# A ring of PSUM bank pairs with a hidden product after every segment, and rows without pads, in a two-layer convolution kernel

## What was changed

PSUM becomes one tensor `banks` of eight banks, used as a ring of four pairs. A round has eight segments: two updates, conv1's second half of block n-2, conv2's second half of n-3, conv0's second half of n, two updates, conv2's first half of n-2, conv0's first half of n+1, conv1's first half of n-1. Each segment fills one pair, and behind each stands one hidden product, which fills the two pairs after it. `emptied` and `before_segment` hold PE's waits for pairs to be emptied. The rows have no pads: the centre tap comes first and covers the whole bank, the two others write and read two runs of 255 columns. x, xr and the output are loaded and stored in halves; `hid` is a ring of five tiles; ACT alone copies y and makes c1; one DVE instruction instead of two makes half of the output; c1 is turned with four DMAs a half instead of six. POOL clears four tiles instead of nine, adds the bias in four pieces instead of two, and conv0's first half waits for its own weights and data only. Around the build, the host layout of xs, xr and out changes to halves without pads.

```diff
-TAPS = 3
-RING = 3
-COPIES = 12
+TAPS = (1, 0, 2)
+HIDS = 8 * BLOCKS
+HID_RING = 5
+X1_RING = 3
+def seg_pair(i):
+    return (1 - i) % 4
...
-        x_sb = sbuf("x_sb", [P, 2, DUOS, SIDE * WP])
+        x_sb = [sbuf(f"x_sb{q}", [P, DUOS, COLS]) for q in range(2)]
-        hid = [sbuf(f"hid{i}", [P, DUOS, COLS]) for i in range(2 * STRIPES)]
+        hid = [sbuf(f"hid{i}", [P, DUOS, COLS]) for i in range(HID_RING)]
-        even = psum("even")
-        odd = psum("odd")
+        banks = ctx.enter_context(nc.psum_tensor("banks", [P, 8, COLS], f32))
...
+            def turn_c1(n, k):
+                here, to = c1_sb[n % 2], c1_turned[n % 2]
+                odd_to = to if k == 0 else c1_turned[(n + 1) % 2]
+                for half in range(2):
+                    even, odd = even_odd(half)
+                    sp.dma_start(to[even, 2 * k:2 * k + 2, :], here[even, 2 * k:2 * k + 2, :]).then_inc(c1_copied[k], 16)
+                    sp.dma_start(odd_to[odd, 2 - 2 * k:4 - 2 * k, :], here[odd, 2 * k:2 * k + 2, :]
+                                 ).then_inc(c1_copied[k], 16)
             def step(n):
+                if exists(n - 1):
+                    sp.wait_ge(x1_ready, 4 * (n - 1) + 2)
+                    turn_x1(n - 1, 0)
+                    if exists(n):
+                        load_xr(n, 0)
+                if exists(n - 2):
+                    sp.wait_ge(c1_ready, 2 * (n - 2) + 2)
+                    turn_c1(n - 2, 1)
+                if exists(n - 3):
+                    sp.wait_ge(out_ready, 2 * (n - 3) + 2)
+                    store(n - 3, 1)
+                if exists(n + 1) and n >= 0:
+                    sp.wait_ge(conv0_done, 2 * n + 2)
+                    load_x(n + 1, 1)
+                if exists(n - 1):
+                    sp.wait_ge(x1_ready, 4 * (n - 1) + 4)
+                    turn_x1(n - 1, 1)
+                    if exists(n):
+                        load_xr(n, 1)
+                if exists(n - 2):
+                    sp.wait_ge(out_ready, 2 * (n - 2) + 1)
+                    store(n - 2, 0)
+                if exists(n + 2):
+                    sp.wait_ge(conv0_done, 2 * (n + 1) + 1)
+                    load_x(n + 2, 0)
+                if exists(n - 1):
+                    sp.wait_ge(c1_ready, 2 * (n - 1) + 1)
+                    turn_c1(n - 1, 0)
+            sp.dma_start(conv0[:], conv0_w).then_inc(conv0_loaded, 16)
+            load_x(0, 0)
...
-            for tile in (*x1_sb, *x1_turned, *c1_sb, *c1_turned):
+            for tile in (*x1_turned, *c1_turned):
                 nc.gpsimd.memset(tile[:], 0.0).then_inc(cleared, 1)
...
+            def conv(into, weights, at, tile, slot, rows, step):
+                tap = TAPS[step]
+                to, src = wide(into), wide(tile[:, slot, :])[rows]
+                w = (slice(1, W), slice(0, W), slice(0, W - 1))[tap]
+                r = (slice(0, W - 1), slice(0, W), slice(1, W))[tap]
+                return nc.tensor.matmul(to[:, :, w], weights[rows, at, tap, :], src[:, :, r],
+                                        start=(step == 0), stop=(step == 2))
+            def bank(pair, at, c):
+                return banks[QUAD * c:QUAD * (c + 1), 2 * pair + at, :]
+            def conv0_(q, pair):
+                for step in range(3):
+                    for c in range(4):
+                        for k in range(2):
+                            last = conv(bank(pair, k, c), conv0, 0, x_sb[q], c, slice(HALF * k, HALF * (k + 1)), step)
+                last.then_inc(conv0_done, 1)
...
+            def update(n, j, pair):
+                pe.wait_ge(relu_act, 8 * n + 2 * j + 2)
+                pe.wait_ge(relu_dve, 8 * n + 2 * j + 2)
...
+            def before_segment(n, i):
+                if hids(8 * n + i - 5) > 0:
+                    pe.wait_ge(relu_dve, hids(8 * n + i - 5))
+                if 8 * n + i - 6 >= HIDS:
+                    emptied(n, i - 4)
+                    emptied(n - 1, i)
+            def hidden(n, i, slot_ready):
+                m = 8 * n + i - 4
+                if not 0 <= m < HIDS:
+                    return
+                b, j, row = m // 8, m % 8 // 2, m % 2
+                if slot_ready:
+                    pe.wait_ge(y_ready, 2 * b + j // 2 + 1)
+                emptied(n, i - 1)
+                if m > 0:
+                    pe.wait_ge(relu_act, m)
...
+                pair = seg_pair(i)
                 for c in range(DUOS):
                     rows = slice(QUAD * c, QUAD * (c + 1))
+                    last = nc.tensor.matmul(banks[:, 2 * ((pair + 1 + c // 2) % 4) + c % 2, :], mix1[rows, row, :],
+                                            y_sb[rows, j, :], start=True, stop=True)
             def step(n):
+                if exists(n - 1):
+                    before_segment(n, 1)
+                    update(n - 1, 0, seg_pair(1))
+                    update(n - 1, 1, seg_pair(1))
+                hidden(n, 1, False)
+                if exists(n - 2):
+                    before_segment(n, 2)
+                    conv1_(n - 2, 1, seg_pair(2))
+                hidden(n, 2, False)
...
+                if exists(n + 1):
+                    before_segment(n, 7)
+                    pe.wait_ge(x_loaded[0], 16 * (n + 1) + 16)
+                    conv0_(0, seg_pair(7))
+                hidden(n, 7, False)
+                if exists(n - 1):
+                    before_segment(n, 8)
+                    for q in range(2):
+                        pe.wait_ge(x1_copied[q], X1_COPIES * n)
+                    conv1_(n - 1, 0, seg_pair(8))
+                hidden(n, 8, True)
+                if n == -1:
+                    pe.wait_ge(weights_loaded, 16 * LOADS)
+                    pe.wait_ge(cleared, 4)
...
             # ACT
+                relu_hidden(n, 7)
+                if exists(n + 1):
+                    copy_y(n + 1, 0, seg_pair(7))
+                if exists(n - 1):
+                    relu_c1(n - 1, 0, seg_pair(8))
+                relu_hidden(n, 8)
...
             # DVE
+            def add_x1(n, k, pair):
+                dve.wait_ge(conv2_done, 2 * n + k + 1)
+                if exists(n - 1):
+                    dve.wait_ge(stored[k], 16 * n)
+                nc.vector.scalar_tensor_tensor(out_sb[:, 2 * k:2 * k + 2, :], banks[:, 2 * pair:2 * pair + 2, :],
+                                               out_bias[:, 0:1], x1_sb[n % X1_RING][:, k::2, :],
+                                               ALU.add, ALU.add).then_inc(out_ready, 1)
```

More of the change, by code:

```diff
@@ L96, in build_program, with rounds, even_odd @@
         block = ctx.enter_context(nc.Block())
[L98 to L102, removed]
+        def rounds(step):
+            for n in range(-1, BLOCKS + LAG):
                 step(n)
+        def even_odd(half):
+            at = HALF * half
+            return slice(at, at + QUAD), slice(at + QUAD, at + HALF)
         @block.sync
         def _(sp):
[L107 to L115, removed]
-                for half in range(2):
[L117 to L121, removed]
-            def step(n):
-                if exists(n - 2):
[L125 to L131, removed]
@@ L165, in _ @@
             pool.wait_ge(tables_ready, 2)
-            steps(step)
+            rounds(step)
         @block.tensor
         def _(pe):
[L170 to L203, removed]
@@ new lines, in conv2_ @@
+            def conv2_(n, k, pair):
+                for step in range(3):
+                    for u in range(2):
+                        for d, (tile, at) in enumerate(((c1_sb[n % 2], k), (c1_turned[(n + k) % 2], 1 - k))):
+                            for q in range(2):
+                                last = conv(bank(pair, q, 2 * u + d), conv2, d, tile, 2 * at + u,
+                                            slice(HALF * q, HALF * (q + 1)), step)
+                last.then_inc(conv2_done, 1)
@@ new lines, in update @@
+            def update(n, j, pair):
+                pe.wait_ge(relu_act, 8 * n + 2 * j + 2)
+                pe.wait_ge(relu_dve, 8 * n + 2 * j + 2)
+                for row in range(2):
+                    for c in range(DUOS):
+                        last = nc.tensor.matmul(bank(pair, j % 2, c), mix2[:, row, :],
+                                                hid[(8 * n + 2 * j + row) % HID_RING][:, c, :],
+                                                start=(row == 0), stop=(row == 1))
+                last.then_inc(upd_done, 1)
@@ L307, in _, with relu_hidden @@
+            pe.wait_ge(conv0_loaded, 16)
+            rounds(step)
         @block.scalar
         def _(act):
[L309 to L312 removed]
+            def relu_hidden(n, i):
+                m = 8 * n + i - 4
+                if 0 <= m < HIDS:
+                    pair = (seg_pair(i) + 1) % 4
+                    act.wait_ge(h_done, m + 1)
+                    nc.scalar.activation(hid[m % HID_RING][:, 0:2, :], banks[:, 2 * pair:2 * pair + 2, :], ACT.Relu,
```

(4 more changed lines are left out.)

378 lines of the change are left out of this document (167 added, 211 removed).

## The program it belongs to

```python
# x: (32, 16, 256, 256); conv weights (16, 16, 3, 3); w1 (128, 16); w2 (16, 128)
y   = conv3x3_same(x, conv_w)                                   # layer 0
h   = relu(einsum('bchw,kc->bkhw', y, w1) + b1[None, :, None, None])
upd = einsum('bkhw,ck->bchw', h, w2) + b2[None, :, None, None]
x1  = x + upd
c1  = relu(conv3x3_same(x1, L1_w1) + L1_b1)                     # layer 1
out = conv3x3_same(c1, L1_w2) + L1_b2 + x1
```

## The kernel as it stood

| | |
|---|---|
| Median of 3 runs | 4262.07 us (4261.84 to 4262.34) |
| Profiled execution, its own time | 4267.71 us |
| Its span | 4265.9 us |
| PE busy | 4200.6 us (98%), 53664 matmul records |
| DVE, ACT, POOL busy | 2407.4 us (56%), 1445.8 us (34%), 747.5 us (18%) |
| Mean granted clock of PE | 0.994 |
| DMA | 824.24 MB, mean 193 GB/s; DMA engines busy 62.1% with the data queue |

### One profiled run, no edit

How to read it: one execution, slowest core, us unless ns; L and a number is a source line. 1 busy time by engine, 2 the same in 40 slices (tenths; PEclk the granted TensorE clock), 3 DMA queues, 4 the chain that set the end, 5 groups by cost and what they waited for, 6 DMA issues and landing times.

```text
span 4265.9 us, 116801 instructions
## 1 busy us (share of the span) xinstructions
PE 4200.6 (98%) x53664; PEld 1166.6 (27%) x53664; DVE 2407.4 (56%) x2453; ACT 1445.8 (34%) x1420; POOL 747.5 (18%) x271
## 2 busy tenths in 40 slices
PE   6999999999999999999999999999999999999997
PEld 1222222222222222222222222222222222222222
DVE  3555555555555555555555555555555555555553
ACT  2333333333333333333333333333333333333331
POOL 2111121121112112111211211111121112112111
PEclk8999999999999999999999999999999999999998
DMA  4666666666666666666666666666666666666664
GB/s 134 192 187 207 194 194 199 196 200 190 204 195 194 203 192 199 190 204 195 193 200 195 199 192 204 196 193 201 194 198 189 205 195 195 203 191 199 193 203 123
DMA packets 206407, 824.24 MB, mean 193 GB/s; under 512 B 56544, under 2 KB 57312, under 8 KB 156384
## 3 DMA queue, kind: packets, MB, share of 16 engines
q1 hardware_dynamic: 205920, 816.77, 62.1%
HBM read 408.64 MB, written 135.27 MB: 127 GB/s over the span
## 4 chain that ended last, share of the span: by engine, by line
PE 98%; DVE 1%; SPq 1%; POOL 0%; DMA 0%; issue 0%; ACT 0%; DVEq 0%; ACTq 0%; POOLq 0%
PE odd L214 22%; PE even L201 17%; PE even L179 17%; PE odd L190 16%; PE even L208 13%; PE odd L208 13%; DVE hid L341 0%; DMA x_turned<-x_sb 0%; SPq L120 0%; SPq L119 0%; SPq L121 0%; POOL x_sb L155 0%; DVE out_sb L373 0%; DVE x_sb L346 0%; POOL c_sb L155 0%
## 5 line engine op out<-in xcount | busy, mean ns | idle before, releaser
L161 POOL TENSOR_SCALAR xr_sb<-xr_sb,x_bias_at 128x1024 f32<-128x1024 f32 x258 | 731.2, 2846 | 3456.3 <-DMA xr_sb<-xr 3456.2
L341 DVE TENSOR_SCALAR hid<-odd,mix_bias 128x1024 f32<-128x1024 f32 x516 | 662.3, 1283 | 890.9 <-PE odd L208 890.9
L311 ACT ACTIVATE hid<-even,mix_bias 128x1024 f32<-128x1024 f32 x516 | 575.2, 1115 | 1391.1 <-PE even L208 1391.1
L214 PE MATMUL odd<-hid,mix 128*32 128x512 f32 x8256 | 994.0, 599 | 1.5 <-DVE hid L341 1.5
L311 ACT ACTIVATE hid<-odd,mix_bias 128x1024 f32<-128x1024 f32 x516 | 575.3, 1115 | 1143.6 <-PE odd L208 1143.6
L341 DVE TENSOR_SCALAR hid<-even,mix_bias 128x1024 f32<-128x1024 f32 x516 | 662.5, 1284 | 357.0 <-PE even L208 357.0
L179 PE MATMUL even<-x_sb,conv 64*32 64x512 f32 x12384 | 754.6, 595 | 18.5 <-POOL c_turned L155 17.0
L201 PE MATMUL even<-c_sb,conv 64*32 64x512 f32 x6192 | 750.4, 596 | 13.5 <-DMA c_turned<-c_sb 10.6
L201 PE MATMUL even<-c_turned,conv 64*32 64x512 f32 x6192 | 750.4, 597 | 0.0
L190 PE MATMUL odd<-x_turned,conv 64*32 64x512 f32 x6192 | 718.9, 591 | 6.7 <-DMA x_turned<-x_sb 5.2
L190 PE MATMUL odd<-x_sb,conv 64*32 64x512 f32 x6192 | 718.9, 591 | 0.0
(11 more groups left out here) (16 smaller groups left out, 848.3 us busy)
## 6 DMA issues: line engine op xcount, KB each, us to landing
x_sb<-xs SPq DMA_DIRECT2D x129, 2064.0 KB, 9.6
xr_sb<-xr SPq DMA_DIRECT2D x129, 1024.0 KB, 5.1
out<-out_sb SPq DMA_DIRECT2D x129, 1024.0 KB, 3.9
x_turned<-x_sb SPq DMA_DIRECT2D x516, 129.0 KB, 3.4
x_turned<-x_sb SPq DMA_DIRECT2D x1032, 64.5 KB, 3.3
c_turned<-c_sb SPq DMA_DIRECT2D x516, 129.0 KB, 2.3
c_turned<-c_sb SPq DMA_DIRECT2D x1032, 64.5 KB, 2.0
conv<-conv_w SPq DMA_DIRECT2D x3, 96.0 KB, 2.1
```

The source lines that it names most:

```text
L161: nc.gpsimd.tensor_scalar(xr_sb[:, k::2, :], xr_sb[:, k::2, :], x1_bias_at[:, 2 * n + k:2 * n + k + 1], None, ALU.add).then_inc(xb_ready, 1)
L214: last = nc.tensor.matmul(odd[QUAD * c:QUAD * (c + 1), j, :], mix2[:, row, :], hid[2 * j + row][:, c, :], start=(row == 0), stop=(row == 1))
L311: nc.scalar.activation(hid[2 * j + row][:, 0:2, :], bank[:, 0:2, :], ACT.Relu, bias=mix1_bias[:, 0:1]).then_inc(relu_act, 1)
L341: nc.vector.tensor_scalar(hid[2 * j + row][:, 2:4, :], bank[:, 2:4, :], mix1_bias[:, 0:1], 0.0, ALU.add, ALU.max).then_inc(relu_dve, 1)
```

## A guess before measuring

PE was taken as the bound, 98% of the chain. Span 4265.9 to 4193, -40 us for the rounds and -33 for the ends; 73 off the median 4262.07 gave 4189 us, range 4160 to 4235.

## On the chip

The edit saved 1.8% of the run time.

The changed kernel takes 4184.53 us (median of 4 runs, 4183.90 to 4184.99) against 4262.2 us beside it: a ratio of 0.9818 (95% interval 0.9801 to 0.9835), 77.7 us less. The profiled execution has a span of 4183.1 us. The forecast was 4189 us. The two kernels ran side by side twice more: 4182.93 against 4265.72 us and 4182.57 against 4264.4 us, 82.8 and 81.8 us less.

The account below looks back on a forecast made before the run.

Parts of the forecast that it names:

- The bound: Middle of the kernel: PE is busy 999.70 of 1000 us and stays the bound; 98% of the chain is PE.
- Leavings: Steady round on PE: two fewer switches from an update to another tile shape, -2 x 0.14 = -0.27 us.
- Columns: Off-centre convolution taps on PE: 510 columns streamed for 512, 24 groups a round, -0.04 us a round.
- The sum of the round: Steady round after the change: 32.44 - 0.27 - 0.04 = 32.13 us, 31.98 to 32.44 by the bounds.
- The sum of terms: Round before the change, counted from 68 groups and 18 tile-shape switches: 32.35 us against 32.44 measured.
- Stalls of the ring: PE's hidden products waiting for ACT or DVE to empty PSUM pairs: cost 0; as a rival, chance 0.12.
- the spare: Between ACT's copy of y after hidden product 7 and the eighth product: 0.3 us before PE waits.
- Copies: Turned copies of x1 and c1 on SP's queue: they land before the convolutions that read them, nothing added.
- the 7.5 us: From an x1 update giving way to the last turned copy landing, against 8.67 us until conv1 reads.
- the landing: Last x1 copy of a turn on SP's queue: lands 3.3 us after its start.
- Rival 4: x1's turned copies late for conv1 in segment 8, despite 1 us more than before; chance 0.04.
- The ends: Start and end of the kernel, outside the 129 rounds: 48 us instead of 81, given 40 to 60.

Follow-up runs that it names:

- e3: Changed kernel with the hidden product moved between the two updates of both pairs, 18 leavings a round: 4222.58 us against 4184.5.
- e3b: Changed kernel with only the first pair of updates split by the hidden product, 17 leavings a round: 4199.49 us against 4184.5.
- e1: Changed kernel with all three taps reading and writing the whole 512 columns, shift left out: 4188.17 us against 4184.5.
- e2: Changed kernel with tap 0 writing columns 0 to 254 of each row instead of 1 to 255: 4184.48 us against 4184.5.
- e5: Changed kernel with its start undone, POOL clearing nine tiles and PE waiting for them and all weights: 4190.10 us, +7.2 against the run beside it.
- e7: Changed kernel with the last block's c1 turned as a whole, as before the change: 4191.18 us, +8.6 against the run beside it.
- e4_copy_twice: Changed kernel with one more ACT copy, into an unread tile, ahead of y's copy behind hidden product 7: 4239.79 us against 4182.93.
- after_again: The changed kernel, unedited, run a second time as base for the second set of experiments: 4182.93 us.

## Review

### Why the prediction was right

**The bound.** It stayed PE, and the trace has no wait of a matmul in the middle.

**Leavings.** Forecast -0.27 us a round. e3 and e3b measure 0.14 us a leaving of an update: -0.28. The step is right, and an undisturbed round follows the count: 32.08, 32.22 and 32.36 us with 16, 17 and 18 leavings.

**Columns.** Forecast -0.04, measured -0.040 by e1 (columns and shape together), and e2 finds nothing at the odd start. The Trainium skill's sentence on non-contiguous patterns ("PSUM — Partial Sum Buffer", "Specifications (TRN2)") does not hold for this output: two runs of 255 float32 keep 0.427 us a group. The measurement decides.

**The sum of the round.** 32.13 was forecast and 32.08 came, 6 us in all. The base of 32.44 was a mean over 67 rounds of before, and a few of these had waits. A round without one is 32.42, from 2004.55 in the earlier trace rows to this row of the same trace:

```profile
2036.97 1.92 PE L214 MATMUL odd<-hid,mix 128*32 128x512 f32 x16
```

Of 420 such distances between 500 and 3900 us, 400 are 32.41 or 32.42. So the changed order gained 0.28, the columns 0.04 and the waits that are gone 0.02. Another 0.02 us a round lie in the distances of the convolutions, and no run says what they are. The sum of terms, 32.35, was 0.07 too low.

**Stalls of the ring.** None, as forecast; the spare was put at 0.3 us and is 0.46, in the main because durations of neighbouring ACT instructions overlap.

**Copies.** On time, as forecast, but the 7.5 us is a late case and not the usual one. In 106 rounds of the changed kernel between 500 and 3900 us the last copy of x1 landed 6.5 us after the update at the median, later than 7.5 in 14 of them and after 8.2 at the latest, where 8.67 are there. The term that was read too high is the landing: 3.3 in the earlier trace rows is a median over all copies of this size, and the copy that ends the turn lands after 2.0 at the median, in the kernel before as in the changed one. The waits of e3_split_both, 6 in some 93 rounds, fit this. Rival 4 was thus nearer than the prediction's spare of 1 us says.

**The ends.** Forecast 48 us (40 to 60), measured 44. PE started at 6.89 (6.5 forecast), the second half of conv0 at 13.83 (13.8), the first hidden product stood at 18.20 (17.9), but product 3 of round 2 at 72.20 instead of 75.2. The error is in the clock: I had the bare products of round 0 at 2.09 us each, as in the earlier trace rows, and they took 1.14, with a granted clock of 1.00 from 20 to 30 us; part of that was lost again from 30 to 45 us, at 0.77. The first hidden product came at 15.16 and 16.18 in the other two profiles, so the agreement of 18.20 with 17.9 is in part luck. The last product came 38 us before the end (37), but its parts offset each other: the updates gave way 6.3 us behind that product (4145.44 to 4151.72) where 4.9 was forecast, since PE waited 1.57 us for DVE's ReLU, and the first half of conv1 began 6.7 us behind them, not 7.5. e5 shows 7 us of the start's gain and e7 some 6 of the end's. The other 24 or so are not taken apart by any run. Fewer copies, a fuller clock (0.93 in the first 70 us, 0.83 before) and another fill of the pipeline are candidates.

### What to carry to other kernels

When PE is busy 98% and waits for nothing, count how often the shape of its tiles changes: here each time costs 0.14 to 0.21 us (the 0.14 of an update is shown by experiments, the others are read from distances), and an order with two changes less a round gave 36 of the 83 us. The ends gave 37, of which some 7 are shown to come from a first matmul that waits only for its own data and some 6 from turning c1 in halves in the last block. Distances between starts, not lengths of records, are what such a sum must be made of, on ACT as well as on PE.

### What was unexpected of the hardware

**ACT overlaps its neighbours.** A ReLU listed at 1.12 us and a copy at 1.00 start 1.01 and 0.89 us apart in e4_copy_twice.

**Small DVE instructions were slow while POOL cleared tiles.** The two tables (128x258 float32, SBUF to SBUF) took 1.76 and 1.99 us before (the second is in the earlier trace rows), while POOL was clearing tiles:

```profile
7.95 1.76 DVE L386 TENSOR_SCALAR x_bias_at<-x_keep,x_bias 128x258 f32<-128x258 f32 x1 [7.95 <-DMA c_bias_at<-c_mask]
```

After the change, with POOL idle, they took 0.35 each:

```profile
10.06 0.35 DVE L447 TENSOR_SCALAR x_bias_at<-x_keep,x_bias 128x258 f32<-128x258 f32 x1 [10.06 <-DMA out_bias<-out_b]
10.33 0.35 DVE L449 TENSOR_SCALAR c_bias_at<-c_bias_at,c_bias 128x258 f32<-128x258 f32 x1
```

In e5_late_start, where POOL clears nine tiles again, the tables took 0.76 and 1.97 us. The Trainium skill, "SBUF — State Buffer", section "SBUF: two separate sides", describes a port pair that DVE and GpSimd hold one at a time for a whole instruction; the traces agree in what they show, and no run here separates it from other causes.

**The clock's start varies.** In the changed kernel's first profile the second convolution, 48 records, takes 4.43 us, and in after_again, the same program, 2.80; the granted clock from 10 to 20 us was 0.83 and 1.00. One program's start thus moves by a few microseconds from run to run.
